# Copying delta*u into its PSUM bank on VectorE instead of ScalarE, with a new order of calls on all engines, in a fused Mamba and feed-forward kernel

**Profile.** How to read it: one execution, slowest core, us unless ns; L and a number is a source line. 1 busy time by engine, 2 the same in 40 slices (tenths; PEclk the granted TensorE clock), 3 DMA queues, 4 the chain that set the end, 5 groups by cost and what they waited for, 6 DMA issues and landing times. The chain is left out here.

```text
span 1250.0 us, 18004 instructions
## 1 busy us (share of the span) xinstructions
PE 1057.1 (85%) x5180; PEld 726.6 (58%) x5180; DVE 1095.6 (88%) x1771; ACT 929.4 (74%) x1388; POOL 1020.3 (82%) x920
## 2 busy tenths in 40 slices
PE   7557897989989898989989798998989898968765
PEld 4345575665747566565757565565757566565533
DVE  1899999999999999999999999999999999998410
ACT  3755787897888788798878789787878889774222
POOL 1787898988889899888889898888889998887611
PEclk9767999999999999999999999999999999988969
DMA  7625070433517061342507052251607143250000
GB/s 226 262 82 199 11 272 17 162 135 101 194 31 259 11 231 67 125 172 91 196 14 284 12 190 107 103 193 55 235 11 261 37 150 139 102 194 1 9 1 9
DMA packets 64515, 154.72 MB, mean 124 GB/s; under 512 B 4912, under 2 KB 30320, under 8 KB 64112
## 3 DMA queue, kind: packets, MB, share of 16 engines
q1 hardware_dynamic: 64416, 153.56, 35.1%
HBM read 148.30 MB, written 6.82 MB: 124 GB/s over the span
## 5 line engine op out<-in xcount | busy, mean ns | idle before, releaser
L823 POOL TENSOR_TENSOR state<-state,bc_wide 128x1024 f32<-128x1024 f32 x256 | 602.1, 2374 | 17.2 <-DVE state L1171 17.2
L1171 DVE TENSOR_TENSOR_SCAN state<-decay,b_in 128x512 f32<-128x512 f32 x512 | 595.5, 1207 | 0.0
L397 ACT ACTIVATE decay<-delta,a_neg 128x512 f32<-128x512 f32 x512 | 326.0, 713 | 16.9 <-DVE state L1171 9.2
L1166 DVE TENSOR_TENSOR b_in<-du_rows,bc_wide 128x512 f32<-128x512 f32 x512 | 328.4, 690 | 6.0 <-ACT du_rows L474 5.7
L1448 PE MATMUL y<-ident,state 128*128 128x128 f32 x2048 | 283.8, 287 | 36.1 <-POOL state L823 35.2
L1448 PEld LDWEIGHTS y<-ident,state 128*128 128x128 f32 x2048 | 251.3, 148 | 89.0 <-POOL state L823 52.1
L1466 PE MATMUL work<-hid_a,h 128*128 128x512 f32 x512 | 228.3, 599 | 6.1 <-DVE hid_a L1245 6.1
L1466 PEld LDWEIGHTS work<-hid_a,h 128*128 128x128 f32 x512 | 95.4, 191 | 119.3 <-issue 101.8
L1536 PE MATMUL work<-xn_t,w_conv 128*128 128x512 f32 x256 | 117.1, 601 | 1.8 <-ACT xn_t L416 1.8
L538 ACT ACTIVATE hid_a<-work,hs 128x512 f32<-128x512 f32 x64 | 44.0, 688 | 93.5 <-PE work L1482 93.5
L509 ACT ACTIVATE whole<-work,s 128x512 f32<-128x512 f32 x64 | 44.0, 688 | 93.3 <-PE work L1482 93.1
(11 more groups left out here) (104 smaller groups left out, 1473.2 us busy)
## 6 DMA issues: line engine op xcount, KB each, us to landing
bc_wide<-bc_rows SPq DMA_DIRECT2D x128, 1024.0 KB, 9.1
xh<-in_x SPq DMA_DIRECT2D x16, 256.0 KB, 6.2
x_res<-in_x SPq DMA_DIRECT2D x16, 256.0 KB, 2.7
out<-out_t SPq DMA_DIRECT2D x16, 256.0 KB, 11.1
h<-in_h SPq DMA_DIRECT2D x1, 1024.0 KB, 6.9
h_r<-h_raw SPq DMA_DIRECT2D x1, 1024.0 KB, 8.0
bc_rows<-dbl SPq DMA_DIRECT2D x16, 64.0 KB, 1.6
decay<-in_conv_w SPq DMA_DIRECT2D x1, 512.0 KB, 3.5
```

Of the source, the lines that this page charges most:

```text
L397: nc.scalar.activation(decay[:, unit_of(b, u) % A_SLOTS, k, :], delta[:, c, :], ACT.Exp, scale=a_neg[:, c, n:n + 1]).then_inc(decay_ready, 1)
L823: nc.gpsimd.tensor_tensor(state[:, slot, :, :], state[:, slot, :, :], bc_wide[:, g, 1, :, :], ALU.mult).then_inc(prod_ready, 1)
L1166: nc.vector.tensor_tensor(b_ps[:, k, :], du_ps[:, :], bc_wide[:, g, 0, k, :], ALU.mult).then_inc(input_ready, 1)
L1171: nc.vector.tensor_tensor_scan(state[:, slot, k, :], decay[:, whole_unit % A_SLOTS, k, :], b_ps[:, k, :], 0.0, ALU.mult, ALU.add).then_inc ...
```

**Starting point.**

| what | before |
|---|---|
| time, median of 3 runs | 1252.78 us (1252.58 to 1257.04) |
| the profiled execution's own time | 1252.12 us |
| its span, first to last instruction | 1250.0 us |
| VectorE busy | 1095.6 us, 88% |
| TensorE busy (matmul) | 1057.1 us, 85% |
| GpSimd busy | 1020.3 us, 82% |
| ScalarE busy | 929.4 us, 74%, of it 94.9 us in 74 table loads |
| VectorE busy between 386 and 1086 us (ten sequences) | 667.48 of 700.00 us |
| same stretch: TensorE / ScalarE / GpSimd | 629.26 / 576.30 / 619.35 us |
| granted TensorE clock in that stretch | 0.99 of full speed |

**Computes.**

```python
def _selective_scan(u, delta, A, Bm, Cm, Dp):      # u: 256 channels, 16 states per channel
    def step(h, inp):
        dt_t, u_t, B_t, C_t = inp
        A_bar = jnp.exp(dt_t[..., None] * A)
        h = A_bar * h + dt_t[..., None] * B_t[:, None, :] * u_t[..., None]
        y = jnp.sum(h * C_t[:, None, :], axis=-1)
        return (h, y)
    ...
    return y + u * Dp[None, None, :]

def _L0_attn_ref(x, ...):
    xn = _layernorm(x, norm_w, norm_b)
    x_ssm, z = split(xn @ W_in)
    x_conv = silu(causal_depthwise_conv(x_ssm) + conv_b)
    dt_low, B_mat, C_mat = split(x_conv @ W_x)
    delta = softplus(dt_low @ W_dt + b_dt)
    y = _selective_scan(x_conv, delta, -exp(A_log), B_mat, C_mat, D)
    return x + (y * silu(z)) @ W_out

def _L0_ffn_ref(x, ...):                           # hidden width 512
    h = silu((x @ w1.T) * s1) * ((x @ w2.T) * s2)
    h = gelu((h @ h1.T) * hs1)
    h = gelu((h @ h2.T) * hs2)
    return (h @ w3.T) * s3

x = L0_attn_x                                      # (16, 512, 128)
x = x + _layernorm(_L0_attn_ref(_layernorm(x), ...))
x = x + _layernorm(_L0_ffn_ref(_layernorm(x), ...))
```

**Modification.** The copy of delta*u into `du_rows` leaves ScalarE's list and becomes a `tensor_copy` in VectorE's. The lists of all five engines are put in another order. Below are the function that moves and the `step` lists, which run for 10 of the 16 sequences; `head` and `tail` are changed in the same way, and besides that the preparation of the weights (`weights_upper`, `weights_lower`, `weights_largest`, `weights_all`, `scale_last`, `late_constants`) stands at other places in `head`.

```diff
 ScalarE
-            def copy_du(s, ahead, c):
-                if not s.has(ahead):
-                    return
-                b = s.i + ahead
-                act.wait_ge(du_made, b * DC + c + 1)
-                wait(act, input_ready, unit_of(b, c * PAIRS) * PAIR)
-                nc.scalar.activation(du_ps[:, :], du[:, :], ACT.Copy).then_inc(du_ready, 1)
 VectorE
+            def copy_du(s, ahead, c):
+                if not s.has(ahead):
+                    return
+                b = s.i + ahead
+                dve.wait_ge(du_made, b * DC + c + 1)
+                wait(dve, input_ready, unit_of(b, c * PAIRS) * PAIR)
+                nc.vector.tensor_copy(du_ps[:, :], du[:, :]).then_inc(du_ready, 1)

 VectorE, step
+                gate(s, -1, 1)
                 units(s, 0, [2])
+                deltas(s, 0, 1)
                 result_stats(s, -2)
-                deltas(s, 0, 1)
                 add_residual(s, -1)
...
                 units(s, 0, range(6, 8))
+                copy_du(s, 0, 1)
                 lower_rows(s, -1)
                 units(s, 0, [8])
-                gated_products(s, -1, range(0, 2))
+                gated_products(s, -1, [0])
                 pre_stats(s, 2)
                 gate(s, 0, 0)
-                gated_products(s, -1, [2])
+                gated_products(s, -1, range(1, 3))
                 deltas(s, 1, 0)
                 gated_products(s, -1, [3])
                 units(s, 0, range(9, 16))
+                copy_du(s, 1, 0)
                 units(s, 1, range(0, 2))
-                gate(s, 0, 1)

 ScalarE, step
+                second_gelus(s, -2, [3])
                 exp_table()
                 softplus_logs(s, 0, 1)
-                decays(s, 0, [3])
                 gated_rows(s, -1, 1)
                 normed_rows(s, 1)
-                decays(s, 0, range(4, 11))
+                decays(s, 0, range(3, 8))
                 finish(s, -2)
+                x_conv_silu(s, 1, 0)
                 o1_normed(s, -1)
-                x_conv_silu(s, 1, 0)
                 x_conv_silu(s, 1, 1)
                 z_silus(s, 1, range(0, 2))
                 exp_table()
-                decays(s, 0, [11])
+                decays(s, 0, [8])
                 copy_x_dbl(s, 1)
-                decays(s, 0, [12])
+                decays(s, 0, range(9, 12))
+                upper_rows(s, -1)
                 softplus_parts(s, 1, 0)
-                copy_du(s, 0, 1)
-                upper_rows(s, -1)
                 softplus_logs(s, 1, 0)
                 gates(s, -1, range(0, 4))
                 exp_table()
+                decays(s, 0, [12])
+                gated_rows(s, 0, 0)
                 decays(s, 0, range(13, 16))
-                first_gelus(s, -1, range(0, 2))
-                exp_table()
-                decays(s, 1, range(0, 2))
-                first_gelus(s, -1, range(2, 4))
-                exp_table()
-                decays(s, 1, [2])
-                second_gelus(s, -1, [0])
-                gated_rows(s, 0, 0)
-                copy_du(s, 1, 0)
-                second_gelus(s, -1, range(1, 3))
+                decays(s, 1, [0])
+                first_gelus(s, -1, range(0, 4))
+                exp_table()
+                decays(s, 1, range(1, 3))
+                second_gelus(s, -1, range(0, 2))
                 softplus_parts(s, 1, 1)
-                second_gelus(s, -1, [3])
+                second_gelus(s, -1, [2])

 TensorE, step
-                    gated_turn(s, -1, 0)
                     units(s, -1, [11])
+                    w_delta(s, 0, 1)
+                    units(s, -1, [12])
                     third_layer(s, -2, [0])
-                    units(s, -1, [12])
+                    units(s, -1, [13])
...
                     third_layer(s, -2, [3])
-                    units(s, -1, [15])
-                    last_layer(s, -2)
                     gated_turn(s, -1, 1)
                     turn_normed(s, 1)
+                    last_layer(s, -2)
                     project_out(s, -1)
-                    w_in(s, 1, 0)
                     add_skip(s, 0, 0)
                     units(s, 0, [0])
+                    w_in(s, 1, 0)
                     w_in(s, 1, 1)
-                    units(s, 0, range(1, 3))
+                    units(s, 0, [1])
                     w_gate(s, 1, range(0, 2))
-                    units(s, 0, [3])
                     project_x(s, 1)
+                    units(s, 0, range(2, 4))
...
                     first_layers(s, -1, [0])
-                    units(s, 0, [6])
-                    first_layers(s, -1, [1])
-                    units(s, 0, [7])
-                    first_layers(s, -1, [2])
+                    units(s, 0, range(6, 8))
+                    first_layers(s, -1, range(1, 3))
+                    gated_turn(s, 0, 0)
+                    first_layers(s, -1, [3])
                     add_skip(s, 0, 1)
-                    first_layers(s, -1, [3])
-                    units(s, 0, [8])
-                    second_layer(s, -1, range(0, 3))
-                    units(s, 0, [9])
-                    second_layer(s, -1, [3])
+                    second_layer(s, -1, range(0, 2))
+                    units(s, 0, range(8, 10))
+                    second_layer(s, -1, range(2, 4))
                     units(s, 0, [10])
-                    w_delta(s, 1, 1)

 GpSimd, step
-                products(s, -1, [15])
+                lower_first_gelus(s, -2, range(2, 4))
+                products(s, -1, range(13, 16))
                 products(s, 0, range(0, 2))
-                root(s, -2, "fin", yn_ready)
                 add_logs(s, 0, 1)
                 products(s, 0, [2])
-                delta_u(s, 0, 1)
+                root(s, -2, "fin", yn_ready)
+                products(s, 0, [3])
                 root(s, -1, "o1", o1n_ready)
                 add_x2(s, -2)
+                delta_u(s, 0, 1)
                 add_x(s, -1)
-                products(s, 0, range(3, 5))
+                products(s, 0, [4])
...
                 outer_norm(s, 0)
-                products(s, 0, [8])
+                pre_root(s, 2)
                 add_logs(s, 1, 0)
                 delta_u(s, 1, 0)
-                pre_root(s, 2)
-                products(s, 0, range(9, 11))
+                products(s, 0, range(8, 11))
                 lower_first_gelus(s, -1, range(0, 2))
-                products(s, 0, [11])
-                lower_first_gelus(s, -1, range(2, 4))
-                products(s, 0, range(12, 14))
                 both_norms(s, 2)
-                products(s, 0, [14])
+                products(s, 0, range(11, 13))

 SyncE, step (bc_wide groups of a sequence: before 1, 0, 2, 5, 4, 3, 7, 6; after 0, 1, 4, 2, 3, 6, 5, 7)
-                store_out(s, -3)
-                load_wide(s, 0, [7])
-                load_wide(s, 0, [6])
+                load_wide(s, 0, [3])
                 load_x(s, 2)
+                load_wide(s, 0, [6])
+                load_wide(s, 0, [5])
+                load_wide(s, 0, [7])
                 load_residual(s, 0)
+                store_out(s, -2)
                 store_rows(s, 1)
...
```

More of the change, by code:

```diff
@@ L278, in head @@
             def head(s):
+                load_split(s, 0)
                 load_x(s, 0)
-                load_split(s, 0)
                 load_x(s, 1)
                 store_rows(s, 0)
-                load_wide(s, 0, [1])
-                load_wide(s, 0, [0])
-                load_wide(s, 0, [2])
+                load_wide(s, 0, range(0, 2))
+                load_wide(s, 0, [4])
+                load_wide(s, 0, range(2, 4))
+                load_x(s, 2)
+                load_wide(s, 0, [6])
@@ L308, in head @@
-                load_wide(s, 2, [2])
+                load_wide(s, 2, range(0, 2))
+                load_wide(s, 2, [4])
+                load_wide(s, 2, range(2, 4))
+                load_x(s, 4)
+                load_wide(s, 2, [6])
                 load_wide(s, 2, [5])
-                load_wide(s, 2, [4])
-                load_wide(s, 2, [3])
                 load_wide(s, 2, [7])
-                load_wide(s, 2, [6])
-                load_x(s, 4)
                 load_residual(s, 2)
+                store_out(s, 0)
@@ L316, in head @@
                 store_rows(s, 3)
-                load_wide(s, 3, [1])
-                load_wide(s, 3, [0])
-                load_wide(s, 3, [2])
+                load_wide(s, 3, range(0, 2))
+                load_wide(s, 3, [4])
+                load_wide(s, 3, range(2, 4))
+                load_x(s, 5)
+                load_wide(s, 3, [6])
                 load_wide(s, 3, [5])
-                load_wide(s, 3, [4])
-                load_wide(s, 3, [3])
-                store_out(s, 0)
                 load_wide(s, 3, [7])
-                load_wide(s, 3, [6])
@@ L338, in step @@
+                load_x(s, 2)
+                load_wide(s, 0, [6])
+                load_wide(s, 0, [5])
                 load_wide(s, 0, [7])
[L339 to L340 removed]
```

(134 more changed lines are left out.)

419 lines of the change are left out of this document (184 added, 235 removed).

**Outcome.** Change in run time: +1.4%.

The changed kernel takes 1272.99 us (median of 4 runs, 1272.92 to 1273.45), the kernel before beside it 1254.77 us: a ratio of 1.0143, 95% interval 1.0126 to 1.0160. It is slower by about 18 us.

A forecast was written before the change was run, and what follows sets the result against it. VectorE, busy 667.48 of 700 us, was taken to bound the kernel. Per sequence 1.3 us added against 1.3 us returned meant no steady change; with 2 us off at start and end, it predicted 1250 us, range 1234 to 1270.

The forecast's parts named there:

- What bounds the kernel: Steady part, where the change acts: VectorE sets the time, busy 667.48 of 700 us in ten sequences.
- The price of the copies on VectorE: Two copies per sequence on VectorE: 0.6 us each plus 0.1 where the reader follows, 1.3 us; 20 us in all 16.
- The copy fills the gap ahead of xf_lo: VectorE ahead of xf_lo: the second half's copy fills the 0.91 us gap, as ScalarE makes xf_hi ahead of the softplus parts.
- The regrouped gated products give back 0.4 us: VectorE: statistics of xh and a gate move into the 1.67 us gap ahead of the second gated product; 0.4 us returned.
- No new waits: Steady part, all engines' new lists: the forecast counted no wait newly opened by the new order.
- The sum for one sequence: Steady part: 1.3 us added by the copies against 1.3 us returned from gaps, so no change.
- ScalarE's relief is worth nothing: ScalarE: the missing table load and copies ease an engine that doesn't bind, so nothing is gained.
- Start and end, 2 us off: First and last sequences: 2 us saved, as the last sequences wait for others anyway.
- The way to slower, 1273 us: Gaps before xf_lo and gated products stay, copies cost 1.3 us x 16: 1273 us; slower by over 0.5% given 0.31.

**Why the prediction was wrong.**

The forecast was no change, 1250 us in a range of 1234 to 1270; measured were 1272.99 us, ratio 1.0143. The larger part of the loss is the new order of calls, the smaller one the copies on VectorE. With the copies moved to VectorE in the old order the kernel took 1263.2 us (ratio 1.0057), so some 7 us are the copies' and the remaining 0.86% of the ratio, about 11 us, came only with the new order. With the new order and the copies on ScalarE it took 1275.1 us (ratio 1.0153) at the best of three placings tried, no faster than the changed kernel; the others took 1338.9 us, and 1331.6 us with one of the two copies there. In that best placing the 1.29 us that VectorE was spared came back as 1.43 us of waits for what the copies delayed on ScalarE. So the two parts don't add up as if they were independent.

- **What bounds the kernel: right.** VectorE was busy 667.48 of 700 us in the steady part, and is busy 671.60 now. But this tells only that its gaps are small, not that its work alone sets the time: in the kernel with the new order and the copies on ScalarE (1275.1 us), 1.29 us less of VectorE's work in each sequence left the sequence at 72.85 us, against 72.53.
- **The price of the copies on VectorE, 1.3 us in each sequence: right.** It was 1.29 us (0.58 and 0.71 from start to start), at 0.67 us for one.
- **The copy fills the gap ahead of xf_lo (VectorE's part of the split feed-forward input, which waits for ScalarE's part, xf_hi), 0.9 us back: right.** The gap fell from 0.92 us to nothing; with the copies moved but the old order kept, where ScalarE makes xf_hi behind softplus parts, it fell to 0.36 on the mean (four sequences of ten still waited 0.8 to 0.9 us, the others not at all).
- **The regrouped gated products give back 0.4 us: wrong, the first of two terms that failed.** The four products are paced by a round trip of 2.42 us through TensorE and ScalarE, with three intervals and other work for two. The prediction saw that the third product must wait for its own chunk, and mis-sized what that leaves. One interval stays empty in either order, and its idle time was 1.67 us before and after. The interval that got the statistics and the gate even ended 0.17 us late: TensorE had been given a unit's accumulation ahead of the chunk, and waited 1.05 us for GpSimd there. Instead of 0.4 us returned, 0.20 were lost (1.66 to 1.86). With this regrouping alone in the old order, copies on VectorE, the kernel took 1283.7 us, 20 us more than without; there the gate waited 1.12 us for y, which it doesn't in the changed kernel.
- **No new waits: wrong, the second term, put at nothing without a reason.** The prediction priced two gaps that stood in the trace and no wait that the new lists would open. The statistics of x2 wait 0.40 us in each sequence, since GpSimd does a unit's product of 2.35 us ahead of the root that x2 needs, and then delta*u (1.27 us) ahead of x2. The softplus correction, moved ahead of the result's statistics, starts 0.11 us after the scan's end, just behind the part that it needs from ScalarE, where work that doesn't wait starts 0.08 us ahead of that end.
- **The sum for one sequence.** Counted from start to start, so that a lost overlap of 0.08 us counts beside the idle time: copies +1.29, the gap ahead of xf_lo -0.93, gated products +0.30, x2 +0.50, the correction and the result's statistics +0.24. That is 1.40 of the 1.44 us by which the sequence grew (71.09 to 72.53). The first two terms come to +0.36, and the prediction had +0.4; the other three come to +1.04, and it had -0.4.
- **ScalarE's relief is worth nothing: not contradicted, but no run tested it by itself.** Its busy time fell by 56 us. With the copies moved and the old order kept, the copy ahead of xf_lo (0.58 us) and the wait left there (0.36 on the mean) come to 0.94 us, against the old gap of 0.92, so on the mean nothing was gained there beyond what the copy filled. It had 150 table loads before and 122 after (the table ahead of the diff shows the 74 of one line only); each took 1.28 us in both.
- **Start and end, 2 us off: about right in size.** The span of the profiled execution grew by 21.4 us, 1.7 less than sixteen times 1.44.
- **The way to slower, 1273 us: the right number, in part by luck.** It took the gaps ahead of xf_lo and of the gated products both to stay. The second did stay. The first was filled, and new waits of about its size took its place.

What stays open is which calls one would have to put back to get the 11 us. Moving x2 ahead of delta*u in the changed kernel took away the 0.40 us wait and gave 1280.8 us; putting back the junction between sequences on VectorE, TensorE and GpSimd gave 1300.3 us; delta*u ahead of x2 in the old order cost next to nothing (1264.2 us, against 1263.2 without). The wait moved on each time, so the cost is shown to be the new order's as a whole, and no single call that was tried carries it. The lists of ScalarE and TensorE were not tried by themselves.

**What to carry to other kernels.**

In a pipeline where several engines are over 80% busy and run fixed lists, price a new order by the waits that it can open, engine by engine, not only by those that it closes: here 0.92 us in each sequence were closed and about 1 us opened, beside the 1.29 us of added work. Count intervals and fillers in a paced loop: with three intervals of 2.4 us and work for two, a regrouping only chooses which one stays idle. And an instruction's place can be dearer than its time: a copy of 0.6 us behind a GELU that waited 2.41 us for TensorE made the kernel 6% slower than before (1331.6 us with that copy alone on ScalarE), while with the copy one GELU earlier, and the other half's copy on ScalarE as well, it was 1.5% slower (1275.1 us).

**What the runs showed of the hardware.**

- A copy of 128x512 fp32 from SBUF to PSUM took 0.67 us on VectorE and 0.59 to 0.60 on ScalarE; a one-input pass that stayed in SBUF took 0.43 on VectorE.
- On VectorE, in the changed kernel, an instruction that waited for nothing mostly started 0.08 us before the recorded end of the one ahead; one that reads the result of the one ahead started 0.04 (the copy's reader) to 0.14 us (the correction's steps) after it. In these pairs a dependence cost 0.12 to 0.22 us.
- On ScalarE a table load took 1.28 us and the next activation started 0.02 us behind it (645.41 to 646.71). The Trainium skill, "ScalarE: Activation LUTs", section "What ACT_TABLE_LOAD costs", gives 1283 ns for the load and about 1380 ns more for a drain, 2.66 us in all. The first figure agrees with the trace; the second does not show in it, as the load itself began 0.02 us behind the activation ahead (sp_ln, 644.78 to 645.39), and the measurement decides.
